# Last experts on dispatched rows, in two halves of eight batches

## The chip, the cores and the metric

The kernel runs on one core of a Trainium2 chip. The time is that of one execution on the device, in microseconds. Runs of the same kernel are compared by their medians. The profile is one execution that the hardware recorded: TensorE (PE; its weight loads apart as PEld), VectorE (DVE), ScalarE (ACT), GpSimd (POOL) and SyncE (SP), which issues most transfers.

## The reference, cut to what matters

Two layers, each a cross-attention and a mixture of experts, on x of 16 batches by 112 rows by 256 features. The change touches the last part, the second layer's experts:

```python
def _L1_ffn_ref(h, router_w, rn_g, rn_b, w1, ln_g, ln_b, w2, on_g, on_b):   # 4 experts, hidden 512
    h_norm = layer_norm(h, rn_g, rn_b)
    g = jax.nn.softmax(jnp.einsum('bsd,ed->bse', h_norm, router_w), axis=-1)
    top2_w, top2_idx = jax.lax.top_k(g, 2)
    top2_w = top2_w / (jnp.sum(top2_w, axis=-1, keepdims=True) + EPS_GATE)
    hid = jnp.einsum('bsd,edh->bseh', h, w1)
    hid = jax.nn.relu(layer_norm(hid, ln_g, ln_b))
    expert_out = jnp.einsum('bseh,ehd->bsed', hid, w2)
    ...
    out = jnp.sum(top2_out * top2_w[..., None], axis=-2)
    return layer_norm(out, on_g, on_b)

x = x + jnp.tanh(g_xattn[1]) * _L1_xattn_ref(_layernorm(x, axis=-1), ctx_1024, ...)
x = x + jnp.tanh(g_ffn[1]) * _L1_ffn_ref(_layernorm(x, axis=-1), ...)
```

Each row takes the best two of four experts, so half of all row-expert products are multiplied with a gate of zero if every expert runs on every row.

## The kernel before

Four stages run one after the other, with a barrier of all engines between them: the first attention, the first experts, the second attention (`l1_attention`), the last experts (`l1_experts`). Products in float32 accuracy are made from bf16 high and low parts, three products for one (`three_products`, whose matmuls all have line 51).

The first experts (`l0_experts`, 14 routed experts) work on dispatched rows already: the normed rows xn are scattered to DRAM (xd) sorted by expert, 41 blocks of 128 rows are loaded back (xg, line 1004, three buffers), transposed, split, multiplied with the weights of the block's expert, whose number is read from bexp, and stored (yd, line 1008). SyncE issues for b = 0, 1, ...: load of block b, then the store of block b - 3. On TensorE a step turns block s + 2, projects s + 1 up, and s down. The second attention gathers those rows on GpSimd (line 1484) and adds them with their gates.

The second attention works in iterations i from -6 to 21, one batch each: scores of batch i, the values' product of i - 1 (`mixed`), the direct part of i + 1 (`direct`), transposes of the probabilities (`turn_p`), the last product of i - 1 (`attended`), and, by pairs of batches, norm, transposes and the router's logits of the batches that are ready (`routed`). Each engine has its list written out in this order. GpSimd does the powers for reciprocal roots (lines 1498, 1502), the low parts of context and expert weights, and at the end the power for the router's norm of all 16 batches (line 1521).

The last experts run every expert on every batch: 64 units, expert by expert, 112 rows each. In the step of unit s TensorE projects s up (6 matmuls of 512 columns), transposes z of s - 1 (line 1933), and projects s - 2 down (12 matmuls of 256 columns). VectorE takes the moments (lines 1990, 1994), reciprocal and shift; ScalarE the root (1952), four relus of s - 1 with the norm's scale and bias (1957) and z of s (1962); VectorE the high part of the relu (2004) and the gated sum into acc (2009, 2012); GpSimd the low part (1976). The input is xT, which lies in SBUF; no transfer takes part. After the third unit `choose` works out the gates for all rows, a chain of linked operations on VectorE (2017 to 2040). When all units are done VectorE alone norms, scales and adds (2051 to 2069), and SyncE stores the output in four parts.

Of the kernel before, what the change touches and what calls it, by code (L numbers as in the profile page):

```python
# [1360 lines left out]

class Ready:
# [12 lines left out]
def l1_attention(nc, k, a, yd, f1):  # L1375

    with ExitStack() as ctx:
# [45 lines left out]
        SPLIT_FROM, LOW_FROM = 4, 6  # L1423

# [26 lines left out]
        with nc.Block() as block:  # L1451
# [29 lines left out]
            def _(pool):  # L1481
# [6 lines left out]

                gather(0)
                nc.gpsimd.memset(half[:], -0.5).then_inc(half_set, 1)  # L1490
                pool.wait_ge(half_set, 1)
                for i in range(FIRST, LAST):
# [11 lines left out]
                    if batch(b):  # L1504
# [6 lines left out]
                        nc.gpsimd.tensor_tensor(cTp[1][:, b % CP], cT[:, b % CT], cTp[0][:, b % CP], ALU.subtract).then_inc(ctx_lo, 1)  # L1511
                    n = i - LOW_FROM
# [7 lines left out]
                pool.wait_ge(r2_ready, 1)  # L1520
                nc.gpsimd.tensor_tensor(k.rstd2[:], v3[:], half[:, 0:1].broadcast_to([T, B]), ALU.pow).then_inc(r2_done, 1)
                pool.wait_ge(r2_done, 1)

            @block.tensor
            def _(pe):
# [60 lines left out]
                def direct(b):  # L1586
# [3 lines left out]
                    at_least(pe, qbk_done, b)  # L1590
                    row = slice(b * T, (b + 1) * T)
# [42 lines left out]
                for i in range(FIRST, LAST):  # L1634
# [14 lines left out]
                    if i % 2 == 0 and pair((i - 4) // 2):  # L1649
                        if i == 6:  # L1650
                            pe.wait_ge(off_done, 1)
                        turn_x((i - 4) // 2, X3, xn3_done, xt3_lo, x3_full)
# [4 lines left out]
            def _(act):  # L1657
# [32 lines left out]
                for i in range(FIRST, LAST):  # L1690
# [41 lines left out]
                    if batch(i + 2) and i >= 0:  # L1732
                        ctx_high(i + 2)
                    n = i - SPLIT_FROM
# [8 lines left out]
            def _(dve):  # L1743
# [53 lines left out]

                for i in range(FIRST, LAST):
# [12 lines left out]
                    if i == 6:  # L1811
                        dve.wait_ge(off_full, 1)
                        dve.wait_ge(log_full, 1)
                        nc.vector.tensor_copy(f1.offset[:], k.ps[:T, X3, 0:E1]).then_inc(off_done, 1)
                    if i % 2 == 1 and pair((i + 1) // 2):
# [13 lines left out]
                    if batch(i + 1):  # L1829
                        b = i + 1  # L1830
                        dve.wait_ge(qbk_done, b + 1)
                        dve.wait_ge(cb_done, b + 1)
# [23 lines left out]
                    if i == 2:  # L1856
                        router()
                    if i == 8:
                        dve.wait_ge(vec_in, 64)
                        ts(f1.on[:], f1.on[:], k.tg_f[:T, 1:2], None, ALU.mult).then_inc(on_done, 1)  # L1860
                tt(low[:], mv3[:, :, 1], rstd3[:], ALU.mult).then_inc(r2_step, 1)
                dve.wait_ge(r2_step, 1)
                tt(low[:], low[:], rstd3[:], ALU.mult).then_inc(r2_step, 1)
                dve.wait_ge(r2_step, 2)
                dve.wait_ge(rstd3_done, NP)
                ts(v3[:], low[:], LN_EPS, None, ALU.add).then_inc(r2_ready, 1)
                dve.wait_ge(log_full, NP)
                nc.vector.tensor_copy(f1.logits[:], logits).then_inc(log_done, 1)
                dve.wait_ge(log_done, 1)


def l1_experts(nc, k, a, f1):

    with ExitStack() as ctx:
        sb = lambda name, shape, dt: k.sb("f1_" + name, shape, dt, ctx)
        sem = lambda name: k.sem("f1_" + name)
        gate = sb("gate", [T, B, E1], F32)
        w1, w2, ln, on = f1.w1, f1.w2, f1.ln, f1.on
        L, EX, tmp, first, second = (sb(n, [T, B, E1], F32) for n in ("L", "EX", "tmp", "first", "second"))
        order = sb("order", [T, E1], F32)  # L1880
        red, total = sb("red", [T, B], F32), sb("total", [T, B], F32)
        order_set, step, exp_ready, exp_done = sem("orderset"), sem("step"), sem("expready"), sem("exp")
        over_e = lambda ap: ap.unsqueeze(2).broadcast_to([T, B, E1])
        over_b = lambda ap: ap.unsqueeze(1).broadcast_to([T, B, E1])

        acc = sb("acc", [T, B, D], F32)
        stats, mv = sb("stats", [T, 2, 6], F32), sb("mv", [T, 2, 2], F32)
        std, rstd, shift, eps = (sb(n, [T, 2], F32) for n in ("std", "rstd", "shift", "eps"))
        z = sb("z", [T, 2, HID], F32)
        rf = sb("rf", [P, 2, HM, T], F32)  # L1890
        rh, rl = sb("rh", [P, 2, HM, T], BF16), sb("rl", [P, 2, HM, T], BF16)
        (eps_set, up_full, st_done, var_done, std_done, rstd_done, shift_done, z_done, t_full, relu_done, r_hi, r_lo,
         y_full, y_used) = (sem(s) for s in ("epsset", "upfull", "st", "var", "std", "rstd", "shift", "z", "tfull",
                                             "relu", "rhi", "rlo", "yfull", "yused"))

        passed = sem("passed")

        class Unit:

            def __init__(self, e, r):  # L1900
                self.e, self.r, self.b, self.odd, self.n = e, r, r.b, r.odd, e * B + r.b

        def units(eng, emit, choose):

            for e in range(E1):
                PEEL = 2 if e else 4
                before = lambda r: Unit(e, turn(r)) if r >= 0 else Unit(e - 1, turn(B + r)) if e else None
                for r in range(PEEL):
                    if e == 0 and r == 2:
                        choose()  # L1910
                    emit(Unit(e, turn(r)), before(r - 1), before(r - 2))
                h = PEEL // 2
# [242 lines left out]
```

## Time and profile before

| | us |
|---|---|
| median of 3 runs | 1112.41 (1110.75 to 1116.7) |
| the profiled execution | 1110.29 |
| its span | 1108.6 |
| mean granted TensorE clock | 0.904 of full |
| TensorE busy | 868.3 (78%) |
| VectorE busy | 658.0 (59%) |
| ScalarE busy | 519.2 (47%) |
| GpSimd busy | 353.2 (32%) |

The four stages follow in the span: the first attention until about 330 us, the first experts until about 655, the second attention until 821, the last experts from 826 to the end. Spans of instructions are read as start, duration, engine, line, operation, output and inputs; the bracket behind one is the idle time of the engine before it, and who ended it.

### The profile page before, as it was taken

What the parts mean: (1) busy time and instruction counts of PE and PEld (TensorE: products, weight loads), DVE (VectorE), ACT (ScalarE), POOL (GpSimd) and SP (SyncE); (2) the same over time, 40 slices, a digit from 0 to 9 for tenths busy, and PEclk for the clock granted to TensorE, in tenths of its full rate; (3) what the DMA queues carried; (4) which work ended last, traced back from release to release, by engine and by line L of the source; (5) the groups of instructions that cost most, each with busy time, mean ns of one, the idle gap of its engine ahead of it and who ended that gap; (6) DMA issues with size and microseconds to landing.
All of it is one profiled execution on the core that took longest, in us unless ns stands there. A gap on an engine that the chain in (4) does not pass through costs nothing. (4 is left out here: it accounts for less than half of the span.)

```text
span 1108.6 us, 23481 instructions
## 1 busy us (share of the span) xinstructions
PE 868.3 (78%) x7667; PEld 684.5 (62%) x7667; DVE 658.0 (59%) x1537; ACT 519.2 (47%) x1089; POOL 353.2 (32%) x368
## 2 busy tenths in 40 slices
PE   4689999999766762899999955787856898888970
PEld 2366666676456662897777744677834666666650
DVE  8557676777477784563333314777635555555558
ACT  4636556555426543123332312466625666666640
POOL 4276323233002468400000014757711222222220
PEclk9679999999985976899999996888978999999995
DMA  5355222222504455202222233873200000000002
GB/s 150 87 133 145 66 58 69 57 70 61 180 16 157 148 166 197 74 16 68 68 68 68 61 89 95 230 213 109 84 1 1 0 1 0 1 0 0 0 1 66
DMA packets 72953, 85.19 MB, mean 77 GB/s; under 512 B 14550, under 2 KB 61702, under 8 KB 72870
## 3 DMA queue, kind: packets, MB, share of 16 engines
q1 hardware_dynamic: 60630, 60.80, 19.2%
q0 software_dynamic: 9200, 21.46, 7.2%
q10 hardware_dynamic: 3040, 1.81, 0.7%
q8 instruction: 54, 0.88, 0.4%
q14 instruction: 29, 0.24, 0.1%
HBM read 52.90 MB, written 16.25 MB: 62 GB/s over the span
## 5 line engine op out<-in xcount | busy, mean ns | idle before, releaser
L639 DVE TENSOR_REDUCE a_mx<-ps 112x2 f32<-112x750 f32 x128 | 119.8, 936 | 46.4 <-PE ps L322 41.0
L1976 POOL TENSOR_TENSOR f_rl<-f_rf,f_rh 128x448 bf16<-128x448 f32 x64 | 66.3, 1036 | 188.3 <-DVE f_rh L2004 188.3
L51 PE MATMUL ps<-f_w2hi,f_hh 128*128 (+1 forms) x292 | 83.4, 286 | 41.7 <-DVE f_hl L1331 41.7
L1484 POOL DMA_INDIRECT a_yg<-f_yd,pos x32 | 33.6, 1049 | 208.4 <-POOLq L88 200.1
L528 ACT ACTIVATE a_Pf<-ps 125x672 f32<-125x672 f32 x128 | 90.0, 729 | 16.2 <-PE ps L270 15.4
L1329 DVE CAST f_hh<-f_hf 128x512 bf16<-128x512 f32 (+1 forms) x57 | 31.7, 557 | 109.3 <-ACT f_hf L1187 84.3
L1957 ACT ACTIVATE f_rf<-ps,f_ln 128x112 f32<-128x112 f32 x256 | 91.9, 437 | 0.9 <-PE ps L1933 0.9
L51 PE MATMUL ps<-f_w2hi,f_rh 128*112 128x256 bf16 x256 | 73.2, 286 | 19.8 <-POOL f_rl L1976 19.1
L322 PE MATMUL ps<-a_stkK,a_stkQ 96*112 96x375 bf16 x256 | 69.1, 353 | 19.7 <-DMA a_stkK<-a_KS 9.9
L51 PE MATMUL ps<-f_w2hi,f_hl 128*128 (+1 forms) x292 | 83.0, 284 | 0.0
L51 PE MATMUL ps<-f_w2lo,f_hh 128*128 (+1 forms) x292 | 82.7, 283 | 0.0
L51 PE MATMUL ps<-f_xgThi,f_w1hi 128*128 128x128 bf16 x328 | 73.8, 227 | 7.4 <-issue 4.8
L51 PE MATMUL ps<-f_xgTlo,f_w1hi 128*128 128x128 bf16 x328 | 70.6, 217 | 0.0
L51 PE MATMUL ps<-f_xgThi,f_w1lo 128*128 128x128 bf16 x328 | 70.3, 217 | 0.2
L51 PE MATMUL ps<-f_w2lo,f_rh 128*112 128x256 bf16 x256 | 70.4, 275 | 0.0
L51 PE MATMUL ps<-f_w2hi,f_rl 128*112 128x256 bf16 x256 | 70.4, 275 | 0.0
L545 POOL DMA_DIRECT2D a_stkK<-a_KS x96 | 51.3, 542 | 46.8 <-DVE a_KS L606 30.3
L2004 DVE CAST f_rh<-f_rf 128x448 bf16<-128x448 f32 x64 | 25.2, 394 | 66.7 <-ACT f_rf L1957 66.7
L51 PEld LDWEIGHTS ps<-f_w2hi,f_hh 128*128 128x128 bf16 (+1 forms) x292 | 34.6, 118 | 48.8 <-DVE f_hl L1331 42.4
L270 PE MATMUL ps<-a_stkQ,a_stkK 98*125 98x224 bf16 (+1 forms) x384 | 60.3, 267 | 2.4 <-DMA a_stkQ<-a_cneg 2.3
L1952 ACT ACTIVATE f_std<-f_mv,f_eps 112x1 f32<-112x1 f32 x64 | 18.8, 295 | 91.0 <-DVE f_mv L1994 91.0
L1187 ACT ACTIVATE f_hf<-ps 128x512 f32<-128x512 f32 x41 | 24.5, 597 | 77.0 <-PE ps L51 77.0
(363 smaller groups left out, 2612.2 us busy)
## 6 DMA issues: line engine op xcount, KB each, us to landing
f_raw<-F_w SPq DMA_DIRECT2D x28, 512.0 KB
a_ctxF<-ctxT SPq DMA_DIRECT2D x16, 375.0 KB, 3.3
a_cT<-ctxT SPq DMA_DIRECT2D x16, 375.0 KB
a_cR<-ctx SPq DMA_DIRECT2D x16, 375.0 KB
f_xd<-a_zero POOLq DMA_DIRECT2D x1, 5248.0 KB, 19.9
f_xg<-f_xd SPq DMA_DIRECT2D x41, 128.0 KB, 2.2
f_yd<-f_yo SPq DMA_DIRECT2D x41, 128.0 KB, 1.7
a_stkK<-a_KS SPq DMA_DIRECT2D x96, 46.9 KB, 2.4
```

The costliest lines, as they stand in the source:

```text
L51: ins = nc.tensor.matmul(out, l, r, start=first and i == 0, stop=last and i == len(steps) - 1)
L270: last = nc.tensor.matmul(psST[:C, j % 2, c, :QW], stkK[:, b.slot, j // JJ, j % JJ, c * C:(c + 1) * C], stkQ[:, bass.ds(b.b, 1), j // JJ, ...
L322: last = nc.tensor.matmul(psMX[:T, h, :S], stkQ[0:96, bass.ds(n.b, 1), j // JJ, j % JJ, h * T:(h + 1) * T].rearrange("p o q -> p (o q)"), ...
L528: nc.scalar.activation(Pf[:, s % PB], psST[:C, s % 2, :SC, :QW], ACT.Exp).then_inc(exp_done, 1)
L545: pool.dma_start(stkK[32 * a:32 * a + 32, w.slot, :, jj, :], KS[32 * jj:32 * jj + 32, w.odd, part])\
L639: nc.vector.reduce_max(mx[:, n.odd, 2 * j:2 * j + 2], psMX[:T, :, :S], AX).then_inc(mx_red, 1)
L1187: nc.scalar.activation(hf[:, 0:HM * P], k.ps[:, 2 * s.odd, :], ACT.Silu).then_inc(act_done, 1)
L1329: nc.vector.tensor_copy(hh[:, s.odd, 0:n], hf[:, 0:n]).then_inc(h_hi, 1)
L1484: nc.gpsimd.indirect_dma_start(out=yg[:, i, b, :], out_offset=None, in_=yd, in_offset=bass.IndirectOffsetOnAxis(k.pos[:, i, b:b + 1], 0), ...
L1957: nc.scalar.activation(rf[:, t.odd, i, :], k.ps[:, 2 + t.odd, i * T:(i + 1) * T], ACT.Relu, bias=ln[:, 1, t.e, i:i + 1], scale=ln[:, 0, t. ...
L1976: nc.gpsimd.tensor_tensor(rl[:, t.odd], rf[:, t.odd], rh[:, t.odd], ALU.subtract).then_inc(r_lo, 1)
L2004: nc.vector.tensor_copy(rh[:, t.odd], rf[:, t.odd]).then_inc(r_hi, 1)
```

## The change

The last experts run only on the two experts chosen for a row. Each half of the 16 batches (HB = 8) is sorted by expert into NB1 = 17 blocks of 128 rows, 34 blocks in all. Rows are scattered to xd on GpSimd, 16 scatters a half, and gathered back from a new DRAM tensor (f1_yd) by 16 gathers a half.

The first half's choice stands in the second attention: logits and norm in iteration 12 (COUNT), the choice in 13 (CHOOSE) and 14, where TensorE makes the rank products ahead of `direct(15)`, the places at the end of 14 (RANK), three scatters an iteration on GpSimd from 15 (SCATTER). GpSimd waits for all of them before the stage ends. The second half's choice stands in steps -1 to 4 of the last experts, its scatters in steps 6 to 13. The rows of the first half are combined beside the second half's blocks, those of the second half after the last block. The loops of the last experts, rolled before, are written out.

```diff
+HB = B // 2
+NB1 = (2 * HB * T - E1 - (2 * HB * T - E1) % P) // P + E1
...
+                def again(h):
+                    pool.wait_ge(r2_ready, h + 1)
+                    nc.gpsimd.tensor_tensor(k.rstd2[:, f1.half(h)], v3[:, f1.half(h)], half[:, 0:1].broadcast_to([T, HB]),
+                                            ALU.pow).then_inc(r2_done, 1)
...
+                    if i >= SCATTER:
+                        if i == SCATTER:
+                            pool.wait_ge(pos_done, 1)
+                        for _ in range(3):
+                            if rows:
+                                scatter(*rows.pop(0))
...
-                nc.gpsimd.tensor_tensor(k.rstd2[:], v3[:], half[:, 0:1].broadcast_to([T, B]), ALU.pow).then_inc(r2_done, 1)
-                pool.wait_ge(r2_done, 1)
+                again(1)
+                pool.wait_ge(r2_done, 2)
+                pool.wait_ge(scattered, 16 * 2 * HB)
...
+                    if b == RANK + 1:
+                        pe.wait_ge(mb_done, 1)
+                        pe.wait_ge(made, 5)
+                        rank_products(nc, f1, rank).then_inc(rank_done, 1)
```

In the last experts, SyncE's new list, TensorE's step, and two of VectorE's operations:

```diff
+                for b in range(BLOCKS + AHEAD):
+                    if b < BLOCKS:
+                        if b == NB1:
+                            sp.wait_ge(scattered, 16 * 2 * HB)
+                        if b >= 3:
+                            sp.wait_ge(x_full, b - 2)
+                        sp.dma_start(xg[:, b % 3, :], xd[b * P:(b + 1) * P, :]).then_inc(xg_in[b % 3], 16)
+                    d = b - AHEAD
+                    if d >= 0:
+                        sp.wait_ge(y_out, d + 1)
+                        sp.dma_start(yd[d * P:(d + 1) * P, :], yo[:, d % 3, :]).then_inc(y_st[d % 3], 16)
+                    if b >= STORE and (b - STORE) % 2 == 0:
+                        store(late.pop(0))
...
+                for n in STEPS:
+                    g, s, t, m = (block_at(n + d) for d in (1, 0, -1, -2))
+                    if n == RANK:
+                        pe.wait_ge(mb_done, 1)
+                        rank_products(nc, f1, rank).then_inc(rank_done, 1)
+                    if g is not None:
+                        turned(g)
                     if s is not None:
...
+                        expert[s] = pe.value_load(f1.bexp[0:1, s // NB1, s % NB1:s % NB1 + 1], min_val=0, max_val=E1 - 1)
+                        up(s)
                     if t is not None:
+                        turn_hidden(t)
                     if m is not None:
+                        down(m)
...
+                def high(t):
+                    dve.wait_ge(relu_done, HM * t + HM)
+                    at_least(dve, y_full, t - 1)
+                    nc.vector.tensor_copy(rh[:, t % 2], rf[:, t % 2]).then_inc(r_hi, 1)
+
+                def out(m):
+                    dve.wait_ge(y_full, m + 1)
+                    if m >= 3:
+                        dve.wait_ge(y_st[m % 3], 16 * (m // 3))
+                    nc.vector.tensor_copy(yo[:, m % 3, :], k.ps[:, 4 + m % 2, 0:D]).then_inc(y_out, 1)
```

AHEAD is 3 and STEPS runs from -1 to 38. `turned(g)` waits for xg_in and transposes two tiles; ScalarE and VectorE split them into xgT, which replaces xT in `up`. VectorE's step is x_low(n + 1), moments(n), high(n - 1), out(n - 2); ScalarE's is x_high(n + 1), the root of n, the expert's number and relu(n - 1), z of n; GpSimd's is the low part of n - 1 with scatters or gathers behind it.

What moves on the engines, first SyncE in the last experts, before; `out` is the kernel's output, and the branches are the stage's limits:

```order
L1451 UNCONDITIONAL_BRANCH
L2076 UNCONDITIONAL_BRANCH
L2080 DMA out<-xs 112x4x256 x4
L2047 UNCONDITIONAL_BRANCH
```

and now, from the stage's first instruction; f_xg are the loaded rows of a block, f_yo its results:

```order
L1548 UNCONDITIONAL_BRANCH
L2080 UNCONDITIONAL_BRANCH
L2093 DMA f_xg<-f_xd 128x256 x4
L2097 DMA f_yd<-f_yo 128x256
L2093 DMA f_xg<-f_xd 128x256
L2097 DMA f_yd<-f_yo 128x256
L2093 DMA f_xg<-f_xd 128x256
```

SyncE had four stores at the end; now a load of block b + 1 stands behind every store of block b - 3.

VectorE, one unit of the last experts before, out of its loop; f1_rf is the relu's output, f1_rh its high part:

```order
L1990 BN_STATS f1_stats<-ps 112x6
L1994 BN_AGGR f1_mv<-f1_stats 112x2
L1997 RECIPROCAL f1_rstd<-f1_std 112x1
L1999 SCALAR_TENSOR_TENSOR f1_shift<-f1_mv,f1_rstd 112x1
L2002 ISA
L2004 CAST f1_rh<-f1_rf 128x448
```

and one block now:

```order
L2275 TENSOR_TENSOR f1_xgTlo<-ps,f1_xgThi 128x256
L2280 BN_STATS f1_stats<-ps 128x6
L2283 BN_AGGR f1_mv<-f1_stats 128x2
L2286 RECIPROCAL f1_rstd<-f1_std 128x1
L2288 SCALAR_TENSOR_TENSOR f1_shift<-f1_mv,f1_rstd 128x1
L2294 CAST f1_rh<-f1_rf 128x512
L2300 COPY f1_yo<-ps 128x256
```

The split of the gathered rows has come in front, and the copy of the block's result, for which SyncE's store waits, stands last.

VectorE in iteration 14 of the second attention, before:

```order
L1802 TENSOR_REDUCE a_low<-ps 112x1
L1805 TENSOR_SCALAR a_shift<-a_low,a_qbk 112x1
L1809 TENSOR_TENSOR a_mTlo<-ps,a_mThi 128x224
L1833 SCALAR_TENSOR_TENSOR xs<-ps,tg_x,xs 112x256
L1840 RECIPROCAL a_rden<-a_den 112x1
```

and now, from the same reduction; f_Mb marks the chosen experts for the rank products on TensorE, whose result is f_rank's input:

```order
L1949 TENSOR_TENSOR a_mTlo<-ps,a_mThi 128x224
L1414 SCALAR_TENSOR_TENSOR f_L<-f_pick,f_L 112x32
L1415 TENSOR_REDUCE f_top<-f_L 112x8
L1416 TENSOR_TENSOR f_pick<-f_L,f_top 112x32
L1417 TENSOR_TENSOR f_tmp<-f_pick,f_order 112x32
L1418 TENSOR_REDUCE f_red<-f_tmp 112x8
L1419 TENSOR_TENSOR f_pick<-f_tmp,f_red 112x32
L1962 TENSOR_TENSOR f_Mb<-f_pick 112x32
...
L1983 COPY f_rank<-ps 112x36
L1985 SCALAR_TENSOR_TENSOR xs<-ps,tg_x,xs 112x256
```

Between the low part of the values' product and the addition to xs stand 15 operations more.

## Rows read from the trace of the kernel before

**Rows 1.** Stretches: start:end, length, busy and count of PE, PEld, DVE, ACT, POOL, clock, DMA, GB/s.
```profile
900.00:950.00 50.00, 45.01 (x302) 33.17 (x303) 26.31 (x81) 31.59 (x84) 13.54 (x14) 1.00 0.00 0
```
**Rows 2.** Timeline, the last experts' first products and moments, and the chain's step behind them.
```profile
825.70 0.65 PE L51 MATMUL ps<-f_w1hi,xT_hi 128*112 128x512 bf16 x1 [6.69 <-PEq L88]
828.59 0.70 DVE L1990 BATCH_NORM_STATS2 f_stats<-ps 112x6 f32<-112x512 f32 x1 [2.59 <-PE ps L51]
...
1078.28 5.32 DVE f_statsall L2051 x16
```
**Rows 3.** Timeline of one steady unit of the last experts: start, duration, engine, line, operation.
```profile
941.84 0.38 PE L51 MATMUL ps<-f_w1hi,xT_hi 128*112 128x512 bf16 x1
...
943.45 0.60 PE L1933 MATMUL ps<-ident,f_z 112*128 112x112 f32 x4 [0.16 <-ACT f_z L1962]
943.51 0.69 DVE L1990 BATCH_NORM_STATS2 f_stats<-ps 112x6 f32<-112x512 f32 x1
...
944.56 0.29 ACT L1952 ACTIVATE f_std<-f_mv,f_eps 112x1 f32<-112x1 f32 x1 [1.24 <-DVE f_mv L1994]
...
944.76 1.44 ACT L1957 ACTIVATE f_rf<-ps,f_ln 128x112 f32<-128x112 f32 x4
...
945.66 0.27 PE L51 MATMUL ps<-f_w2lo,f_rh 128*112 128x256 bf16 x1
...
946.23 0.39 DVE L2004 CAST f_rh<-f_rf 128x448 bf16<-128x448 f32 x1 [0.98 <-ACT f_rf L1957]
```
**Rows 4.** First experts: page's transfers (KB, us to landing), timeline, and queue durations (min/median/max).
```profile
f_xg<-f_xd SPq DMA_DIRECT2D x41, 128.0 KB, 2.2
f_yd<-f_yo SPq DMA_DIRECT2D x41, 128.0 KB, 1.7
...
518.07 0.32 SPq L1008 DMA_DIRECT2D f_yd<-f_yo  x1
518.43 0.43 SPq L1004 DMA_DIRECT2D f_xg<-f_xd  x1
520.88 0.43 DVE L1329 CAST f_hh<-f_hf 128x512 bf16<-128x512 f32 x1 [2.11 <-ACT f_hf L1187]
521.97 0.44 PE L1081 MATMUL ps<-ident,f_xg 128*128 128x128 f32 x2 [0.34 <-DMA f_xg<-f_xd]
522.44 0.43 SPq L1004 DMA_DIRECT2D f_xg<-f_xd  x1
...
522.82 0.23 PE L51 MATMUL ps<-f_xgThi,f_w1hi 128*128 128x128 bf16 x1 [0.41 <-issue]
522.86 0.42 DVE L1322 TENSOR_TENSOR f_xgTlo<-ps,f_xgThi 128x256 bf16<-128x256 f32 x1 [0.82 <-ACT f_xgThi L1180]
...
L1133 PEldq TENSOR_LOAD <-f_bexp x41: 295/301/493, 485.4 to 647.9; - x41
```
**Rows 5.** Stretches of 4 us in the second attention; the last three columns are clock, DMA, GB/s.
```profile
764.00:768.00 4.00, 0.87 (x9) 0.62 (x6) 4.00 (x2) 0.00 (x0) 4.00 (x3) 1.00 0.38 81
768.00:772.00 4.00, 2.88 (x19) 2.88 (x19) 2.66 (x10) 3.24 (x10) 0.18 (x1) 0.61 0.31 110
```
**Rows 6.** Timeline and landing times: attention's end, a linked operation, scatters, gathers.
```profile
804.88 0.62 DVE L1785 TENSOR_TENSOR xT_lo<-ps,xT_hi 128x448 bf16<-128x448 f32 x1
...
818.32 2.90 POOL L1521 TENSOR_TENSOR rstd<-a_v,a_half 112x16 f32<-112x16 f32 x1 [3.86 <-DVE a_v L1866]
...
834.99 0.22 DVE L2017 TENSOR_TENSOR f_L<-f_logits,rstd 112x64 f32<-112x64 f32 x1
...
414.70 0.95 POOL L1036 DMA_INDIRECT f_xd<-xn,pos  x1 [0.30 <-issue]
...
666.10 1.01 POOL L1484 DMA_INDIRECT a_yg<-f_yd,pos  x1 [0.30 <-issue]
...
DMA to landing us min/median/max: 2.9/4.1/5.6
```
**Rows 7.** The chain that ended last, its last step of work: start, duration, engine, tile, line.
```profile
1103.76 1.23 DVE xs L2069
```

More of the change, by code:

```diff
@@ L1491, in _ @@
                 pool.wait_ge(half_set, 1)
+                rows = [(i, b) for b in range(HB) for i in range(2)]
                 for i in range(FIRST, LAST):
@@ L1896, in l1_experts @@
[L1896 to L1912, printed above, removed]
-                with eng.Fori(0, (B - PEEL) // 2) as i:
-                    at = lambda r: Unit(e, Turn(2 * (i + h) + r, i + h + r // 2, r % 2))
-                    emit(at(0), at(-1), at(-2))
-                    emit(at(1), at(0), at(-1))
-            emit(None, Unit(E1 - 1, turn(B - 1)), Unit(E1 - 1, turn(B - 2)))
-            emit(None, None, Unit(E1 - 1, turn(B - 1)))
@@ new lines, in l1_experts, with _, store @@
+        second_of = lambda n: first_of(n - 1)
+        AHEAD = 3
+        STORE = NB1 + 9
+        with nc.Block() as block:
+            @block.sync
+            def _(sp):
+                def store(j):
+                    sp.wait_ge(x_done, j + 1)
+                    sp.dma_start(a["out"][j], k.xs[:, j, :]).then_inc(stored, 16)
+                late = list(range(B))
+                for b in range(BLOCKS + AHEAD):
[11 more added lines that the diff above has]
+                        store(late.pop(0))
+                for j in late:
+                    store(j)
+                sp.wait_ge(stored, 16 * B)
@@ L1968, in _ @@
-                units(act, emit, choose)
+                        relu(t)
+                    if s is not None:
+                        normed(s)
+                    if n == CHOOSE:
+                        act.wait_ge(exp_ready, 1)
+                        nc.scalar.activation(f1.EX[:], f1.L[:], ACT.Exp).then_inc(exp_done, 1)
+                    if first_of(n) is not None:
+                        first(first_of(n))
+                    if second_of(n) is not None:
+                        last_deviation(second_of(n))
@@ new lines, in _ @@
+                plain = list(range(B))
+                for n in STEPS:
+                    t = block_at(n - 1)
+                    if t is not None:
+                        low(t)
+                    if n == SCATTER:
+                        pool.wait_ge(pos_done, 1)
+                    if n >= SCATTER and rows:
+                        scatter(*rows.pop(0))
+                        scatter(*rows.pop(0))
+                    elif plain and n >= 1:
+                        add_beta(plain.pop(0))
+                    if gathers_of(n) is not None:
+                        j = gathers_of(n)
+                        if j == 0:
+                            for i in range(3):
+                                pool.wait_ge(y_st[i], 16 * len(range(i, NB1, 3)))
+                        gather(j)
@@ L2085, in store @@
+                for j in range(HB, B + 1):
+                    if j < B:
+                        combine(j)
+                    if j > HB:
+                        finish(j - 1)
 def store(nc, k, out):
```

482 lines of the change are left out of this document (324 added, 158 removed).

## The prediction

> **What bounds the kernel now.** I read the stretches table first, then the line of one tile, then a steady unit in the order of time, then the chain that ended last. From 850 us on TensorE is the busy engine: 45.01 of 50 us at full clock, while VectorE has 26.31, ScalarE 31.59, GpSimd 13.54 and the DMA engines nothing [rows 1]. The last experts begin at 825.70 us and their last product is out at 1078.28 us, 252.6 us for 64 units or 3.9 us a unit, fill included [rows 2]. Within a unit nothing waits long: up-projection, transposes and down-projection follow each other on TensorE with gaps of a few tenths [rows 3]. The tail behind it, 1078.28 to 1108.6 us, is 30.3 us. So what counts for the change is the number of units times the length of one step, and what sets a step. Before, no unit waited for a transfer. That is what I look at in the new loop.
>
> **The change, part by part: units.** 64 units of 112 rows become 34 blocks of 128. If a block cost what TensorE has to do for it, this would be a large gain. TensorE's step: 0.85 us from the first transpose of the gathered rows to the first product, as the first layer's experts show it with the expert's number read in between (521.97 to 522.82) [rows 4]; 1.61 us for the up-projection (941.84 to 943.45), 2.32 us for the transposes of z and the down-projection (943.45 to 945.66, and 0.11 for the last product) [rows 3]. That is 4.8 us; I use 4.6, since three of these gaps hold short waits.
>
> **What sets the step instead.** SyncE's list goes in pairs: store block d = b - 3, then load block b + 1. The store waits for out(d) on VectorE, so load k + 4 is issued only behind out(k). out(k) is the last VectorE operation of step k + 2, and TensorE wants block k + 4 as the first thing of step k + 3. There are three buffers for xg, but the queue order leaves no step in between. (The first layer has the same list, yet there a block is turned two steps ahead of its output, not three, so one step lies between: loads at 518.43 and 522.44, 4.0 us apart, and TensorE waited for only a few [rows 4].) So from the fifth block on each step is a closed circle of waits: load lands, transposes, up-projection, moments, root, relu, cast, copy out, store issue, load issue. VectorE does the copy behind the cast of the next block, which waits for relu, which waits behind the root on ScalarE; so TensorE's own down-projection is not even in the circle at full clock. Its terms, at full clock:
> load issue to landing 2.2 us and 0.1 us to TensorE (the page's median; a late one took 3.54 us, 518.43 to 521.97) [rows 4]: 2.3;
> transpose to first product [rows 4]: 0.85;
> first product to moments, 941.84 to 943.51 [rows 3]: 1.67;
> moments to root, 943.51 to 944.56 [rows 3]: 1.05;
> root to relu: 0.20 before [rows 3], now with an expert number read on ScalarE in between; such a read took 0.301 us on TensorE's queue [rows 4]: 0.50;
> four relus until the cast, 944.76 to 946.23, 1.47 us [rows 3], with 128 columns for 112: 1.53;
> cast of 128x512 0.43 [rows 4] and hand-over 0.03: 0.46;
> copy of 128x256 out of PSUM: not in the trace, nearest is the subtraction of the same shape, 0.42 [rows 4], and 0.03: 0.45;
> hand-over and store issue to load issue, 518.07 to 518.43 [rows 4]: 0.39.
> Sum 9.2 us. In it TensorE works 4.8 us and rests 4.4.
>
> **The clock.** After a stretch with TensorE 0.87 of 4 us busy, the granted clock of the next 4 us was 0.61, that is 1.2 GHz for most of it [rows 5]. A rest of 4.4 us in every step is such a stretch. At 1.2 GHz the first unit's up-projection took 825.70 to 828.59 = 2.89 us instead of 1.67 [rows 2], 1.2 more; the transposes 0.3 more; and z's transposes and the down-projection, doubled, end 4.7 us after the up-projection against 3.5 for the cast, 1.2 more. A step wholly at half clock is then 11.9 us. It also leaves TensorE less rest, so I do not expect every step to be whole at either level. Both bounds, 9.2 and 11.9; I take 10.2, since the low stretch should cover transposes and up-projection mostly, and the down-projection seldom. The Trainium skill (TensorE: Matmul & The Clock Gate, section "HAM oscillation — how this bites in real kernels") says that where bursts of products are parted by waits for transfers, the gate falls in every wait and each burst begins at the low clock. By that rule alone the sum stands nearer to the upper bound; the row that I have agrees in kind.
>
> **Fill and end.** Steps -1 to 2 need no late load: 4 x 4.6 = 18.4; first load, transposes, split 3.8; 22 linked operations of the second half's choice at 0.25 (0.22 and a hand-over [rows 6]) = 5.5. Together 27.7 us to step 3; it could be 21 if the choice hides, 33 at half clock. Then 29 steps to step 32: 29 x 10.2 = 295.8. From step 32's transposes to the last product, by the terms above for up, moments, root, two relu groups, z 0.8, transposes, cast, GpSimd's rest 1.2, down 1.4 and one step's 4.6: 15.4 us. Total 338.9 against 252.6: +86.3 us. Rank products and places (steps 3 and 4) are behind a copy out that already released the load; with 2.3 us of landing ahead they cost under 1 us each. Sixteen scatters on GpSimd, two a step, fit in its rest. The first half's combination has the rest of VectorE.
>
> **First half in the second attention.** VectorE's iteration 14 ended at 804.88 + 0.62 = 805.5 us [rows 6]. Added on it: 8 linked operations in iteration 13, 2.0 us; about 0.5 in 12; in 14 TensorE waits for Mb before direct(15) and has nine small products, about 4 us with what is queued behind (turn_p, attended); 11 operations of places, 2.8 us. pos is ready at 814.8. Then GpSimd issues 16 scatters of 0.95 us each with 0.30 between them [rows 6]: 20.0 us, and only then the second half's pow. The pow of 16 columns took 2.90 us [rows 6]; I take half of it, 1.5, for eight, and 0.4 for the last pair's. That ends at 836.7 against 818.32 + 2.90 = 821.2 us. +15.5 us; the attention itself would end before that. Bounds: +7 if nothing else is delayed (the scatters alone reach 805.5 + 22.3), +22 with slow scatters.
>
> **Tail.** Copy and store issue 0.8, landing 1.7 [rows 4], 15 x 1.31 = 19.7 us to the last of 16 gathers (1.01 with 0.30 between), its landing 2.9 to 4.1, 3.5 taken [rows 6], combination and finish 3.0, last store 1104.99 to 1108.6 = 3.6 [rows 7]: 32.3 against 30.3, +2.0.
>
> **Sum** against the profiled execution's 1110.29: + 86.3 + 15.5 + 2.0 = 1214.1, rounded 1214. The median of the runs is 2.1 us above that execution, less than any term is sure to.
>
> **Rivals.**
> A, the load is hidden, because something in the circle runs ahead. Then a step is TensorE's 4.6 us, 29 x 5.6 = 162.4 less: 1052 us, faster by 5.2%. For it: the first layer's experts run so at 4.0 us a block [rows 4]. Against: the index arithmetic above. The point where gain turns to loss is a step of 10.2 - 103.8 / 29 = 6.6 us; two of the circle's terms would have to be absent.
> B, every step whole at 1.2 GHz: 29 x 1.7 = 49.3 more, 1263 us. For it: the row of the clock. Against: such steps leave less rest.
> C, the clock stays up: 29 x 1.0 less, 1185 us. For it: a rest of 4.4 us may fall across two short busy stretches.
> D, the circle as forecast, but the scatters cost the attention nothing: 1199 us.
> The other side of my forecast is A.
>
> **How the numbers follow.** Forecast with D's neighbourhood 0.62 (steps 9.5 to 11.0), B 0.13, C 0.18, A 0.06, else 0.01. The range leaves out A and the far end of B and C: 1165 to 1262; the step's bounds alone give 1185 to 1263, the attention -9 to +6, the fill -7 to +5. Chances, with 0.5% as what a measurement can tell from no change: faster 0.06, same 0.01, slower 0.93.
>
> **What would show it.** In the new profile: TensorE about half busy in the last 350 us, and its largest wait there on the load of xg, about 4 us each, some 30 times; SyncE waiting for yo's copy before each store; load issues 9.2 to 11.9 us apart; granted clock 0.6 to 0.9 there; GpSimd's scatters as the last work of the attention. If load issues lie 4 to 5 us apart, the reading of the queue is wrong, and with it the sign.

## The result, and the profile after

| | us |
|---|---|
| kernel before, median of 4 runs | 1111.58 (1103.97 to 1116.7) |
| changed kernel, median of 4 runs | 1237.63 (1236.94 to 1242.25) |
| ratio, with its 95% interval | 1.114 (1.110 to 1.118) |
| the profiled execution after | 1242.25 |
| its span, mean granted clock | 1240.5, 0.831 of full |

The changed kernel is slower by 126 us. The forecast was 1214, with a range of 1165 to 1262.

The profile's page of the changed kernel; first the engines, then a group (busy time and mean ns of one, then the idle time just before and what ended it), then the transfers:

```profile
PE 844.8 (68%) x7078; PEld 641.7 (52%) x7093; DVE 640.9 (52%) x1486; ACT 478.0 (39%) x975; POOL 398.9 (32%) x423
...
L2112 PE MATMUL ps<-ident,f_xg 128*128 128x128 f32 x68 | 20.3, 397 | 154.7 <-DMA f_xg<-f_xd 154.7
...
f_xg<-f_xd SPq DMA_DIRECT2D x75, 128.0 KB, 2.2
```

The waits of the changed kernel between 861 and 1208 us, for TensorE and for SyncE's queue; us in total, times, longest:

```profile
PE ps L2112 <- DMA f_xg<-f_xd: 154.7, 31, 21.0
...
SPq L2097 <- DVE f_yo L2300: 313.8, 33, 19.3
```

TensorE waits for a load 31 times, SyncE 33 times for VectorE's copy out: the two waits that the forecast named. A stretch of 100 us in the blocks (columns as in [rows 1]):

```profile
900.00:1000.00 100.00, 55.13 (x229) 32.12 (x231) 26.75 (x82) 28.21 (x69) 27.40 (x28) 0.67 0.14 43
```

Where [rows 1] had 45 of 50 us at full clock, TensorE is now busy for 55 of 100 at 0.67, and in these 55 the slow products count with their longer times. No engine is full, nor the DMA (0.14). One step, in the order of time (start, duration, engine, line, operation), answering to [rows 3]; it lies later, where the granted clock is 0.83:

```profile
1083.27 0.61 PE L51 MATMUL ps<-f_w1hi,f_xgThi 128*128 x1 [0.41 <-issue]
...
1086.04 0.70 DVE L2280 BATCH_NORM_STATS2 f_stats<-ps 128x6 f32<-128x512 f32 x1 [2.31 <-PE ps L51]
...
1087.06 0.29 ACT L2170 ACTIVATE f_std<-f_mv,f_eps 128x1 f32<-128x1 f32 x1 [3.78 <-DVE f_mv L2283]
...
1087.81 1.50 ACT L2179 ACTIVATE f_rf<-ps,f_ln 128x128 f32<-128x128 f32 x4 [0.45 <-issue]
...
1089.35 0.43 DVE L2294 CAST f_rh<-f_rf 128x512 bf16<-128x512 f32 x1 [1.60 <-ACT f_rf L2179]
1089.69 0.42 DVE L2300 COPY f_yo<-ps 128x256 f32<-128x256 f32 x1
...
1090.13 0.32 SPq L2097 DMA_DIRECT2D f_yd<-f_yo  x1
1090.50 0.43 SPq L2093 DMA_DIRECT2D f_xg<-f_xd  x1
...
1092.77 0.44 PE L2112 MATMUL ps<-ident,f_xg 128*128 128x128 f32 x2 [4.75 <-DMA f_xg<-f_xd]
...
1093.61 0.61 PE L51 MATMUL ps<-f_w1hi,f_xgThi 128*128 x1 [0.41 <-issue]
```

This is the closed circle of the forecast, and every term can be read: load to transposes 2.27, to the first product 0.84, moments to root 1.02, root to relu 0.75, relus to cast 1.54, cast to copy 0.34, copy to store 0.44, store to load 0.37. The term from first product to moments is 2.77 us (1083.27 to 1086.04), that of an up-projection at 1.2 GHz: its products stand 0.42 to 0.43 us apart (1084.09, 1084.52, 1084.94), against 0.21 to 0.22 at full clock. The sum is 10.3, and the loads on either side of this step are 10.22 apart. The load of the fifth block was issued at 884.19, that of the 34th at 1186.22: 302.0 us for 29 steps, 10.41 each on average, 10.2 to 11.0 one by one.

The other part is the second attention. Its end in the changed kernel; a_rstd L1610 is the power for the norm of a pair of batches, rstd L1593 that for the router's norm:

```profile
807.92 5.04 DVE L1402 TENSOR_TENSOR f_L<-f_logits,rstd 112x32 f32<-112x32 f32 x1
808.63 0.74 POOL L1616 TENSOR_TENSOR xs<-xs,a_cb 112x256 f32<-112x256 f32 x1
809.31 1.53 POOL L1619 TENSOR_TENSOR a_cTlo<-a_cT,a_cThi 128x750 bf16<-128x750 f32 x1
810.77 2.14 POOL L1641 TENSOR_TENSOR f_w2lo<-a_raw,f_w2hi 128x1024 bf16<-128x1024 f32 x1
812.99 0.19 DVE L1403 TENSOR_TENSOR f_L<-f_L,f_offset 112x32 f32<-112x32 f32 x1
...
826.58 0.17 DVE L1447 CAST f_pos<-f_posf 112x16 int32<-112x16 f32 x1
...
830.19 0.95 POOL L1587 DMA_INDIRECT f_xd<-xn,f_pos  x1 [0.30 <-issue]
836.84 0.71 POOL L1610 TENSOR_TENSOR a_rstd<-a_v,a_half 112x2 f32<-112x2 f32 x1 [5.69 <-DVE a_v L2003]
837.76 1.00 POOL L1587 DMA_INDIRECT f_xd<-xn,f_pos  x1 [0.20 <-issue]
...
853.88 1.67 POOL L1593 TENSOR_TENSOR rstd<-a_v,a_half 112x8 f32<-112x8 f32 x1
```

Two things stand there that the forecast did not have. The first linked operation took 5.04 us for 0.2. And after three scatters GpSimd stood still for 5.69 us, with thirteen more scatters behind the operation that waited.

### The profile page after: what moved, and what is told of

Its sections match the earlier page's. It is cut to its first block and busy times, and to the rows that moved or that the text cites. A ratio compares the mean times of both kernels' runs of the same rounds, so it can differ in the third digit from the quotient of the medians.

```text
span 1240.5 us, 22029 instructions
## 1 busy us (share of the span) xinstructions
PE 844.8 (68%) x7078; PEld 641.7 (52%) x7093; DVE 640.9 (52%) x1486; ACT 478.0 (39%) x975; POOL 398.9 (32%) x423
## 5 line engine op out<-in xcount | busy, mean ns | idle before, releaser
L2112 PE MATMUL ps<-ident,f_xg 128*128 128x128 f32 x68 | 20.3, 397 | 154.7 <-DMA f_xg<-f_xd 154.7
L2226 POOL TENSOR_TENSOR f_rl<-f_rf,f_rh 128x512 bf16<-128x512 f32 x34 | 39.1, 1151 | 264.3 <-DVE f_rh L2294 264.3
L1581 POOL DMA_INDIRECT a_yg<-f_yd,pos x32 | 33.0, 1030 | 209.6 <-POOLq L88 200.9
L2112 PEld LDWEIGHTS ps<-ident,f_xg 128*128 128x128 f32 x68 | 9.0, 183 | 163.6 <-DMA f_xg<-f_xd 163.2
L2275 DVE TENSOR_TENSOR f_xgTlo<-ps,f_xgThi 128x256 bf16<-128x256 f32 x34 | 14.4, 424 | 94.5 <-ACT f_xgThi L2164 94.4
L2164 ACT ACTIVATE f_xgThi<-ps 128x256 bf16<-128x256 f32 x34 | 13.0, 383 | 124.4 <-PE ps L2112 124.4
L539 POOL TENSOR_TENSOR a_ctxL<-a_ctxF,a_ctxH 128x750 bf16<-128x750 f32 x16 | 25.6, 1602 | 106.7 <-ACT a_ctxH L428 106.7
L2280 DVE BATCH_NORM_STATS2 f_stats<-ps 128x6 f32<-128x512 f32 x34 | 23.7, 698 | 67.3 <-PE ps L51 67.3
L2179 ACT ACTIVATE f_rf<-ps,f_ln 128x128 f32<-128x128 f32 x136 | 51.3, 456 | 16.0 <-issue 15.5
```

The costliest lines, as they stand in the source:

```text
L539: nc.gpsimd.tensor_tensor(ctxL[:, row.odd], ctxF[:, row.odd], ctxH[:, row.odd], ALU.subtract).then_inc(ctx_lo, 1)
L1581: nc.gpsimd.indirect_dma_start(out=yg[:, i, b, :], out_offset=None, in_=yd, in_offset=bass.IndirectOffsetOnAxis(k.pos[:, i, b:b + 1], 0), ...
L2112: last = nc.tensor.transpose(k.ps[:, 6 + g % 2, t * P:(t + 1) * P], xg[:, g % 3, t * P:(t + 1) * P], k.ident[:])
L2179: nc.scalar.activation(rf[:, t % 2, i, :], k.ps[:, 2 + t % 2, i * P:(i + 1) * P], ACT.Relu, bias=ln[:, 1, bass.ds(e, 1), i], scale=ln[:, 0 ...
L2226: nc.gpsimd.tensor_tensor(rl[:, t % 2], rf[:, t % 2], rh[:, t % 2], ALU.subtract).then_inc(r_lo, 1)
```

## Experiments: is it the circle

**The order of the queue.** One number of SyncE's list is changed, so that a load goes out behind a store one block older. (The first store of the output moves along, to keep its place among the steps.)

```diff
-        AHEAD = 3
-        STORE = NB1 + 9
+        AHEAD = 4
+        STORE = NB1 + 10
```

> Each store of a block waits one load further back: SyncE issues load b + 1 behind the store of block b - 4 (AHEAD 4 for 3, the first output store moved with it). Theory: what sets a step is the closed circle from the copy out of block k to the load of block k + 4, 10.4 us long in the changed kernel. With one step of slack it has two steps to close in, so a step falls to the larger of half of it, 5.2 us, and what the engines need for themselves, 4.6 to 5. 29 steps x (10.4 - 5.2) = 151 less: 1237.6 - 151 = about 1087 us, between 1065 and 1105, and TensorE's wait for the load of xg all but gone. Rival 1: the transfers or the low clock set the step, not the order of the queue; then at half clock TensorE's own work, about 8 us a step, sets it and the time is near 1170. Rival 2: the queue's order has no part, and the time stays at 1237.

Measured: 1087.6 us, 0.977 (0.972 to 0.982) of the kernel before. The gain over the changed kernel is 150 us, where 151 was expected. (The start of the second attention wanders from one profile to the next, 651.86 to 662.09 us in the nine kernels in which everything ahead of it is the same. A cleaner measure is the last stage alone, from SyncE's first load to the end of the span: 379.1 us in the changed kernel, 227.9 here, 151.2 less.) The stretch of its blocks:

```profile
900.00:1000.00 100.00, 78.92 (x484) 48.79 (x492) 50.97 (x151) 56.00 (x143) 52.46 (x54) 0.97 0.26 80
```

TensorE's wait for loads, from the waits between 860 and 1055 us:

```profile
PE ps L2112 <- DMA f_xg<-f_xd: 26.7, 8, 20.9
```

Two loads that follow each other, from SyncE's timeline:

```profile
962.67 0.43 SPq L2093 DMA_DIRECT2D f_xg<-f_xd  x1
...
967.25 0.43 SPq L2093 DMA_DIRECT2D f_xg<-f_xd  x1
```

Of the wait for loads 5.8 us are left besides the first (26.7 - 20.9). The two loads are 4.58 us apart, as most of the first twenty are; the same transfers come twice as densely, and the clock came back without anything being done for it. Both rivals fall: neither the transfers nor the clock set the step. The low clock was a result of the circle.

**One term of the circle.** VectorE copies out before it casts:

```diff
-                    if t is not None:
-                        high(t)
                     if m is not None:
                         out(m)
+                    if t is not None:
+                        high(t)
```

> VectorE copies the result of block n - 2 out before it casts the relu of block n - 1; nothing else changes. Theory: the copy was ready for its product since 1088.05 in the step of the changed kernel's profile and started at 1089.69 only because it stands behind the cast; the circle loses 1.64 us in each of 29 steps, a step is 8.8 us, 1237.6 - 47 = about 1190 us. If the down-projection falls to half clock in exchange, about 1.3 us of it come back: 1225. Rival, the copy's place is not in what sets the step: 1237.

Measured: 1187.3 us, 1.072 (1.066 to 1.077) of the kernel before; 50 us less than the changed kernel for two lines in another order. Its last stage is 326.4 us, 52.7 less. Its loads are 8.64 us apart on average (873.87 to 1124.33, 29 steps), 1.78 less than before the swap. The expected 1.64 is the wait for the relus and the cast; the other 0.14 was not traced to a term. A step is as long as what stands in the circle, and VectorE's order decides what stands in it.

**The clock alone.** TensorE's rest is filled with products of constants that nobody reads:

```diff
                         down(m)
+                        for _ in range(36):
+                            nc.tensor.matmul(k.ps[:, 6 + n % 2, D:2 * D], w1[0][:, 0, 0, 0:P], w1[0][:, 0, 0, 0:D], start=True, stop=True)
```

> After each down-projection TensorE makes 36 products of 256 columns of constants into a PSUM region that nobody reads, 3.9 us at full clock, in the rest of 4.75 us before the next load. Theory: the up-projection runs at half clock because of that rest; with it filled the granted clock in the blocks is above 0.9, first product to moments takes 1.67 us for 2.79, a step is 9.3 us and the time 1237.6 - 29 x 1.12 = about 1205 us. Rival: the clock doesn't come back for such products, or they delay the transposes of the next block; then a step is 10.4 us or longer, up to 13 us (1310).

Measured: 1206.9 us, 1.086 (1.083 to 1.089) of the kernel before. The stretch, which answers to the one of the changed kernel above:

```profile
900.00:1000.00 100.00, 80.74 (x649) 64.40 (x659) 29.52 (x90) 31.29 (x77) 30.10 (x30) 1.00 0.16 48
```

The clock is at its upper level, and the step 9.22 us on average (884.23 to 1151.69, 29 steps). So the circle at full clock is 9.2 us long and the low clock adds 1.2 us to each step. That second part is 34.6 us of the 302 (the whole kernel gained 30.7, its last stage 32.8); the other 267 would be there at any clock. Circle and clock are told apart by these three runs: opening the circle, shortening it, and holding the clock up within it.

## Experiments: what the first half's choice costs in the attention

**GpSimd's port.** The last two low parts of the weights, 2.14 us each, are taken from iterations 12 and 13 and put behind the power in iteration 14:

```diff
-                    n = i - LOW_FROM
-                    if 0 <= n < 2 * E1:
+                    if i == RANK:
+                        pool.wait_ge(rank_done, 1)
+                    for n in {CHOOSE - 1: (), CHOOSE: (), RANK: (6, 7)}.get(i, (i - LOW_FROM,)):
+                        if not 0 <= n < 2 * E1:
+                            continue
```

> In the second attention GpSimd's last two low parts of the experts' weights (2.14 us each) move from iterations 12 and 13 to iteration 14, behind the rank products. Theory: VectorE's first linked operation of the choice took 5.04 us for 0.2 because it reads two operands from SBUF and was held until GpSimd's row of four operations had ended at 812.91; with GpSimd free at that point it takes 0.2 to 1.9 us, and the interval between the exponentials of batches 13 and 14 falls from 11.7 us to 7 to 9. The scatters then start 3 to 5 us sooner. Rival: that operation waited for something else (the power of GpSimd that it reads), and still takes about 5 us.

Measured: one run, 1237.6 us, no difference that one run can tell. But the trace does:

```profile
803.52 0.17 DVE L1402 TENSOR_TENSOR f_L<-f_logits,rstd 112x32 f32<-112x32 f32 x1
...
816.33 4.50 DVE L1437 TENSOR_TENSOR f_grid<-f_rank,f_iota 112x28 f32<-112x28 f32 x1
816.60 2.12 POOL L1642 TENSOR_TENSOR f_w1lo<-a_raw,f_w1hi 128x1024 bf16<-128x1024 f32 x1
818.67 2.12 POOL L1644 TENSOR_TENSOR f_w2lo<-a_raw,f_w2hi 128x1024 bf16<-128x1024 f32 x1
820.87 0.18 DVE L1439 TENSOR_REDUCE f_nblk<-f_grid 112x4 f32<-112x28 f32 x1
```

The 5.04 us have become 0.17, and the hold has moved with the two operations: now the comparison of `places` takes 4.50 us and ends with GpSimd's row, at 820.83. Iteration 13 fell from 11.66 us to 7.79 (exponentials at 799.38 and 807.17), as expected; iteration 14 rose from 12.10 to 16.42. That the scatters would start sooner by 3 to 5 us did not come true; what was gained in one place was paid in the next. The rival, that the first operation waited for the power it reads, falls: in the changed kernel that power had ended at 806.58, and with the low parts gone the operation takes 0.17. In both places a VectorE operation with two SBUF operands was held until the last of GpSimd's operations that ran without a gap had ended.

**The port and the scatters' gap.** On top of ahead4 the two low parts stand at the head of iteration 14, where VectorE's operations read PSUM or a single SBUF operand, and seven scatters for three go out ahead of the power that waits:

```diff
                 for i in range(FIRST, LAST):
+                    if i == RANK:
+                        pool.wait_ge(rank_done, 1)
+                        low_part(6)
+                        low_part(7)
...
-                        for _ in range(3):
+                        for _ in range(7 if i == SCATTER else 3):
```

> ahead4, with two changes of GpSimd's list in the second attention: the last two low parts of the weights stand at the head of iteration 14 behind the rank products, where VectorE has no operation with two SBUF inputs; and seven scatters for three follow the wait for pos in iteration 15. Theory: VectorE is held by GpSimd's port whenever it reads two operands from SBUF while a row of GpSimd operations runs (5.04 us in the changed kernel, 4.50 us elsewhere when the low parts were moved onto it). Now no linked operation takes over 1.9 us, iteration 13 is 7.8 us for 11.7, iteration 14 stays at 12.1; the stretch in which GpSimd waited for v of the last pair with 13 scatters behind it (5.7 to 7.0 us) is filled. 3.9 + 5 = 9 us less: 1087.6 - 9 = about 1078.5 us. Rival: filling the gap delays that power, so that nothing of the 5 us is won: 1083.

Measured: 1075.5 us, 0.968 (0.964 to 0.972) of the kernel before; ahead4 had 0.977. That is 0.0085 of 1111, 9.4 us, uncertain by some 7 us by the two intervals. The trace is sharper and has each part:

```profile
806.14 2.12 POOL L1603 TENSOR_TENSOR f_w1lo<-a_raw,f_w1hi 128x1024 bf16<-128x1024 f32 x1 [5.94 <-PE ps L1462]
807.83 0.20 DVE L1988 COPY f_rank<-ps 112x36 f32<-112x36 f32 x1 [1.60 <-ACT a_qbk L1849]
807.94 0.47 DVE L1990 SCALAR_TENSOR_TENSOR xs<-ps,tg_x,xs 112x256 f32<-112x256 f32 x1
808.22 2.13 POOL L1603 TENSOR_TENSOR f_w2lo<-a_raw,f_w2hi 128x1024 bf16<-128x1024 f32 x1
...
811.23 0.18 DVE L1437 TENSOR_TENSOR f_grid<-f_rank,f_iota 112x28 f32<-112x28 f32 x1
...
823.41 0.71 POOL L1619 TENSOR_TENSOR a_rstd<-a_v,a_half 112x2 f32<-112x2 f32 x1 [0.61 <-DVE a_v L2008]
...
835.54 1.67 POOL L1593 TENSOR_TENSOR rstd<-a_v,a_half 112x8 f32<-112x8 f32 x1
```

Beside the same low parts VectorE's copy from PSUM takes 0.20 and its addition with one operand in PSUM 0.47 us, as long as ever; the comparison comes behind them and takes 0.18. The gap before the power is 0.61 us for 5.69. From the exponential of batch 12 to the end of the last power this kernel takes 50.1 us (787.12 to 837.21) where the changed kernel takes 58.9 (796.64 to 855.55) and ahead4, whose attention is the same, 59.3 (793.00 to 852.31). Of the 9, 3.9 are won before the power of the pair (36.3 us behind the exponential for 40.2) and the rest behind it. The rival, that filling the gap wins nothing, falls.

**The scatters alone.** Part of the work is left out: ahead4 without the sixteen scatters of the first half, whose blocks then load old rows.

```diff
-                rows = [(i, b) for b in range(HB) for i in range(2)]
+                rows = []
...
-                pool.wait_ge(scattered, 16 * 2 * HB)
```

> ahead4 with the 16 scatters of the first half left out, and the wait for them at the attention's end (the first half's blocks then load old rows; as much work as before). Theory: the attention's own work is done when VectorE has made v for the last power, 841.65 in the changed kernel's profile, and GpSimd came to that power at 853.88 only because it still had scatters; without them the last stage starts 12 us sooner: 1087.6 - 12 = about 1075 us. Rival: the scatters lie beside the attention's own end (1087).

Measured: 1071.7 us, 0.964 (0.959 to 0.968) of the kernel before; 14.6 us less than ahead4 by the ratios. The same stretch, exponential of batch 12 to the end of the last power, is 44.6 us (792.41 to 837.03). So the scatters are on the path, for 14 to 15 us. 12 were expected, the time by which GpSimd came late to the last power. What they left out is that v itself comes sooner without scatters: in the changed kernel it was ready 45.0 us behind the exponential (841.65), and here the power that waits for it starts 43.0 us behind (835.40). The pairs' powers no longer stand among scatters. The rival falls. The other 13.4 us above the 31.2 of the kernel before (790.02 to 821.22) are the choice on VectorE and TensorE, with the held operations in it (the first linked one takes 5.03 us here too).

## Experiments: a kernel that beats both

ahead4 left something: between 990 and 1030 us its steps are 5.7 to 6.8 us long, not 4.6, at full clock and with VectorE busy 27.79 of the 45 us from 990 on. There the first half's combination stands on VectorE between the copy out and the next moments. One operation of it, with all operands in SBUF, takes 1.27 us beside GpSimd's low part (1003.59 to 1004.74), where it can take 0.48:

```profile
1003.07 0.43 DVE L2294 CAST f_rh<-f_rf 128x512 bf16<-128x512 f32 x1 [1.60 <-ACT f_rf L2179]
1003.41 0.42 DVE L2300 COPY f_yo<-ps 128x256 f32<-128x256 f32 x1
...
1003.75 1.27 DVE L2313 SCALAR_TENSOR_TENSOR f_acc<-f_acc,f_fmv,f_on 112x256 f32<-112x256 f32 x1
```

The next kernel, combine_mid, puts it behind the moments, into those 1.60 us in which VectorE waits for the relus, one step later:

```diff
                     if s is not None:
                         moments(s)
+                    if first_of(n - 1) is not None:
+                        combine(first_of(n - 1))
+                    if second_of(n - 1) is not None:
+                        finish(second_of(n - 1))
...
-                    if first_of(n) is not None:
-                        combine(first_of(n))
-                    if second_of(n) is not None:
-                        finish(second_of(n))
```

> ahead4, with the first half's combination and finish standing on VectorE between the moments of a block and the cast, one step later, for behind the copy out. Theory: in ahead4 a step with a combination takes 6.1 us, one without 4.6, since VectorE's row from moments to moments is closed and the combination adds 1.5 to 2 us to it; in its new place it lies in the 1.6 us in which VectorE waits for the relus. Ten to sixteen steps lose about 1 us each: 1087.6 - 13 = about 1075 us. Rival: the steps there are set by GpSimd's gathers and the port, not by VectorE's row: 1087.

Measured: 1069.3 us, 0.962 (0.958 to 0.965) of the kernel before, 16.7 us less than ahead4 by the ratios. Its steps there are 4.3 to 5.5 us, and the loads from the sixth block to the 34th 4.95 us apart on average (875.08 to 1013.68), for 5.30 in ahead4 (880.46 to 1028.77). In its trace the same work in its new place:

```profile
990.80 0.48 DVE L2305 SCALAR_TENSOR_TENSOR f_acc<-f_yg,f_gate,f_acc 112x256 f32<-112x256 f32 x1
...
992.48 0.43 DVE L2294 CAST f_rh<-f_rf 128x512 bf16<-128x512 f32 x1 [0.52 <-ACT f_rf L2179]
```

VectorE's wait for the relus is 0.52 us there. The 16.7 us are more than the change itself gave: this execution's last stage is 213.7 us for 227.9 in ahead4, 14.2 less, and 13 were expected.

The reason given is only in part shown. The new place does two things at once. It fills a wait, and it takes the operations away from GpSimd's low part: the one at line 2313 took 1.27 us in ahead4 and 0.68 on average here, the one at 2305 0.81 and 0.52. Over eight batches that is an estimated 7 us of the 14 (8 x 0.88). The part of the rival that names the port is therefore not refuted; that GpSimd's gathers set these steps is, since the gathers are the same. No run tells the two gains apart.

Then all of it together:

> ahead4, choice_room and combine_mid together. The three act in different stretches, so their gains add: 1087.6 - 9 - 13 = about 1066 us, between 1058 and 1076, faster than the kernel before (1111).

Measured: 1065.1 us (1061.05 to 1066.47), 0.956 (0.954 to 0.959) of the kernel before. The two gains add to 26.1 us by their ratios and give 22.4 together; by the stretches of the traces they are 9.2 in the attention and 14.2 in the last stage, 23.4. So they add. It beats the kernel before by 4.4% and the changed kernel by 14%. The dispatch of rows was worth making; the changed kernel lost it in the order of three lists.

## The prediction, point by point

**The mechanism and its size were right.** "From the fifth block on each step is a closed circle of waits" is what the profile shows and what ahead4 proves by opening it. The lower bound of the step, 9.2 us, is what the circle measures at full clock, 9.22 in warm. The value taken, 10.2, measured 10.41. Of the terms at full clock only one was off by more than 0.2 us: root to relu, 0.75 for 0.50.

**The upper bound, 11.9, was wrong, and 10.2 was a choice between two bounds of which one was not real.** It added three prices of the low clock: 1.2 us for the up-projection, 0.3 for the transposes of the gathered rows, 1.2 for the down-projection. Only the first exists, so that 10.2 came near 10.41 is in part luck. That first price was paid in every step, and 9.2 + 1.2 is the measured 10.4. The transposes took 0.84 us to the first product, as at full clock. The down-projection was often slow: its products stood 0.21 us apart for 0.11 in part of every step from 886 to 990 us and nearly throughout in the steps from 1124.49 and 1134.72. These two steps took 10.37 and 10.73 us between loads. Two stretches of the changed kernel show the same, with granted clocks of 0.66 and 0.83 and steps of 10.4 and 10.3 us:

```profile
926.00:966.00 40.00, 23.19 (x94) 13.37 (x96) 9.12 (x27) 11.20 (x28) 10.99 (x11) 0.66 0.15 47
...
1046.00:1086.00 40.00, 19.34 (x89) 10.96 (x90) 8.73 (x27) 11.39 (x28) 9.39 (x10) 0.83 0.11 32
```

In the later of the two slow steps the last product of the down-projection starts 3.1 us behind the up-projection (1138.11 to 1141.17), before the cast at 1141.65 has started. The forecast had 4.7 us to the end there, from doubling the 2.32 us of [rows 3]. But those held a wait for GpSimd's low part, which no clock of TensorE doubles. In the trace of the kernel before:

```profile
944.41 0.32 PE L51 MATMUL ps<-f_w2hi,f_rh 128*112 128x256 bf16 x1 [0.36 <-POOL f_rl L1976]
```

The Trainium skill (TensorE: Matmul & The Clock Gate, section "HAM oscillation — how this bites in real kernels") says that the gate falls in every wait and each burst begins at the low clock. This case's trace nearly agrees: in the step shown, the granted clock was 1.00 in the rest and over the transposes at 1082.42, 0.50 from 1083 to 1086 and 1.00 again from 1087. But a burst that is slow only at its start costs 1.2 us, and the sum did not go to the upper bound.

The sum against what was measured in the two spans (1108.6 and 1240.5, a difference of 131.9):

| term | forecast | measured |
|---|---|---|
| runs apart before iteration 12 of the attention | 0 | +6.6 |
| first half's choice and scatters | +15.5 | +27.7 |
| the barrier behind them | 0 | +1.4 |
| fill, first load to the fifth block's transposes | 27.7 | 25.0 |
| 29 steps | 295.8 | 302.3 |
| end, to the last product | 15.4 | 19.6 |
| tail | 32.3 | 32.2 |

Of the first line 4.0 us are no work of the change: the attention began that much later in this execution (SyncE's first issue at 662.09 for 658.10), and the stages ahead of it are the same code. The other 2.6 lie between there and the exponential of batch 12. This stretch is 131.9 us in the kernel before and 132.6 to 136.7 in the nine profiles with the changed attention, so a part of it may be the change's; it was not traced. The last four lines are 379.1 us (861.38 to 1240.5) for the forecast 371.2; before they were 282.9 (825.70 to 1108.6).

**What failed: the attention's +15.5.** It measured +27.7, over its upper bound of +22. Two steps of it were mis-sized. "8 linked operations in iteration 13, 2.0 us": they cost 5.86 us (intervals of the exponentials 11.66 for 5.80), since the first of them was held beside GpSimd for 5.04; "about 0.5 in 12" cost 1.65 by the same cause (one of them, at 797.96, was 1.63 us long and ended with a low part). Iteration 14, forecast at 6.8, cost 7.1. Together places were 14.6 us late for 9.3. The second: "Then GpSimd issues 16 scatters ... 20.0 us". Each was 0.95 with 0.30 between, as said, but the list has three an iteration with a power between them, and that power waits for VectorE. The scatters stood still for 6.6 us (831.14 to 837.76). The forecast took a sum of durations for an engine whose list holds a wait.

Both could have been read before. In the trace of the kernel before, the shift of the norm, 0.15 us long in other iterations, took 0.76 beside a low part and ended with it:

```profile
796.65 2.14 POOL L1516 TENSOR_TENSOR f_w1lo<-a_raw,f_w1hi 128x1024 bf16<-128x1024 f32 x1
...
798.04 0.76 DVE L1828 SCALAR_TENSOR_TENSOR a_nm<-a_mv,a_rstd 112x2 f32<-112x2 f32 x1
```

The Trainium skill has the rule (SBUF — State Buffer, section "Who interferes with whom"): a VectorE instruction with two SBUF inputs contends with a GpSimd instruction that reads SBUF, and the one that comes second is fully blocked. This case's traces agree, 5.04 and 4.50 us for 0.2: each time a GpSimd operation was running when VectorE's began (from 806.54, and in port a power from 815.91). One thing is to add: the hold did not end with that GpSimd instruction but with the last of those that followed it without a gap, the fourth and the third.

**The end, +4.2.** The forecast used full clock and had no combination in these steps. The first half's does stand there (an operation of it, at 1196.23, took 1.27 us), the first up-projection is a slow one, and so is one of the down-projections (products 0.21 us apart from 1203.27 on). How the 4.2 us divide was not tried. The 15.4 can't be rebuilt either: its listed terms, with the values given for them, add to about 13.9.

**The rivals.** A, the load hidden, was the wrong reading of the queue, but the price was right in kind: with the load hidden by ahead4 the kernel is 1087.6, not 1052, because the steps are 5.3 us on average for 4.6 and the attention costs more. B had a wrong price more than a wrong condition: two steps were slow almost throughout, and they took 10.4 and 10.7 us, not 11.9. C, 1185 for a clock that stays up, did not come by itself; with the clock held up by other means it is 1206.9, where the 29 steps gave back 34.6 us for 29 forecast. D, that the scatters cost the attention nothing, is refuted by no_scatters. Its price of 1199 was also too low in the forecast's own terms: it took off all 15.5 us, though the 9.3 of the choice on VectorE stay when the scatters go. In no_scatters 13.4 us stayed.

## What to carry to other kernels

Where a queue's list alternates a store that waits with a load that doesn't, count in steps which result the load is issued behind and which step wants it; if none lies between, the step is the sum of all latencies around, whatever the engines' busy shares say. Any term taken out shortens such a loop (10.41 to 8.64 us a step here, with the clock still at 0.81); one step of slack opened it, and the clock was back at 0.97 with nothing done for it. When small operations go onto VectorE, look at which of them read two SBUF operands and what GpSimd runs just then, and look at each list for a wait ahead of the work that is being added.

## What the runs showed of the hardware

A VectorE operation of 0.2 us with two SBUF operands was held for 5.04 us, through four GpSimd operations that ran one behind the other (from 806.54, 808.63, 809.31 and 810.77). What didn't hold such an operation: scatters. VectorE's 112x8 product of two SBUF tiles at 841.09 us took 0.16 among thirteen of them.

TensorE, busy 55 of 100 us in bursts with about 4.5 us of rest between (133.7 us in 30 waits), was granted 0.67 of full clock. The up-projection near the start of each burst was slow in every step that began with a wait for a load (products 0.43 us apart for 0.22), while how much of the down-projection behind it was slow changed from step to step, from none to nearly all. With products of constants in the rest the granted clock was 1.00 in the same 100 us. In ahead4, busy 79 of 100, it was 0.97 with no such filling.
